# Gram stage with three multiplied blocks and one transposed block per batch

### What is the reference?

```python
def _L2_conv_ref(x, W, gamma):          # x: 8 batches, 256 channels, 16 x 16
    xf = x.reshape(b, c, h * w)
    convx = jnp.einsum('oc,bcn->bon', W, xf)
    xxT = jnp.einsum('bcn,bdn->bcd', xf, xf)
    o = jnp.einsum('bcd,bdn->bcn', xxT, convx)
    o = gamma[0] * o + xf
    return o.reshape(b, c, h, w)
...
x = x + _L2_conv_ref(_gn(x), L2_conv_W, L2_conv_gamma)
x = x + _L3_conv_ref(_gn(x), ...)       # eight experts, the top two of each token
```

### Which lines change?

The Gram matrix's blocks (0,0), (0,1) and (1,1) are multiplied. Block (1,0) is a transposition of the copied block (0,1), done by TensorE into the last quarter of bank 2 ahead of the output product of that batch, one iteration later. ScalarE copies the three multiplied blocks at once, and the fourth on its own after the next batch's `xt` copy. The output product takes its second half of the output rows first; its first half waits for the fourth block (`xx_low`), and so does the next Gram product.

```diff
-        xxt = e_ring[:, 1, :].rearrange("p (s n c) -> p s n c", s=2, n=2)
+        xxt = e_ring[:, 1, :].rearrange("p (s k c) -> p s k c", s=2, k=4)
+        XX_BLOCK = ((0, 1), (3, 2))
...
+        xx_low, xx_turned = sem("xx_low"), sem("xx_turned")
...
+            def lower_block(a):
+
+                act.wait_ge(xx_turned, a + 1)
+                nc.scalar.activation(xxt[:, a % 2, 3], ps[:, 2, 3 * P:4 * P], ACT.Copy).then_inc(xx_low, 1)
+
             for b in range(B + 1):
                 if b < B:
                     act.wait_ge(tr2_done, b + 1)
                     nc.scalar.activation(xt[:, b % 2], bank(b % 2), ACT.Copy).then_inc(xt_done, 1)
+                    if b >= 1:
+                        lower_block(b - 1)
                     act.wait_ge(xx_done, b + 1)
                     if b >= 2:
                         act.wait_ge(o_done, b - 1)
-                    nc.scalar.activation(xxt[:, b % 2], bank(2), ACT.Copy).then_inc(xx_out, 1)
+                    nc.scalar.activation(xxt[:, b % 2, 0:3], ps[:, 2, 0:3 * P].rearrange("p (k c) -> p k c", k=3), ACT.Copy).then_inc(xx_out, 1)
+                else:
+                    lower_block(B - 1)
...
                     pe.wait_ge(xx_out, a + 1)
                     pe.wait_ge(cx_out, a + 1)
+                    nc.tensor.transpose(ps[:, 2, 3 * P:4 * P], xxt[:, a % 2, XX_BLOCK[0][1]], ident[:]).then_inc(xx_turned, 1)
                     if a >= 1:
                         pe.wait_ge(x3_done, a)
-                    for o in range(H):
+                    for o in reversed(range(H)):
+                        if o == 0:
+                            pe.wait_ge(xx_low, a + 1)
                         for h in range(H):
-                            last = nc.tensor.matmul(ps[:, 4, o * N:(o + 1) * N], xxt[:, a % 2, h, o * P:(o + 1) * P],
+                            last = nc.tensor.matmul(ps[:, 4, o * N:(o + 1) * N], xxt[:, a % 2, XX_BLOCK[h][o]],
                                                     cx[:, a % 2, h, :], start=(h == 0), stop=(h == H - 1))
                     last.then_inc(o_done, 1)
                 if b < B:
                     pe.wait_ge(xt_done, b + 1)
                     if b >= 1:
-                        pe.wait_ge(xx_out, b)
+                        pe.wait_ge(xx_low, b)
                     for o in range(H):
                         for n in range(2):
-                            last = nc.tensor.matmul(ps[:, 2, o * C:(o + 1) * C], xt[:, b % 2, n, o * P:(o + 1) * P],
-                                                    xt[:, b % 2, n, :], start=(n == 0), stop=(n == 1))
+                            last = nc.tensor.matmul(ps[:, 2, o * C:o * C + (H - o) * P], xt[:, b % 2, n, o * P:(o + 1) * P],
+                                                    xt[:, b % 2, n, o * P:C], start=(n == 0), stop=(n == 1))
                     last.then_inc(xx_done, 1)
```

### Where does the old version spend its time?

One profiled execution on the slowest core, in us unless ns is written; L12 is line 12 of the kernel. 1 busy time (PEld: TensorE's weight loads), 2 busy tenths in 40 slices (PEclk: granted clock), 3 DMA queues, 4 the chain that ended last, 5 costly groups with the idle time before them and its releaser, 6 DMA issues.

```text
span 639.8 us, 12982 instructions
## 1 busy us (share of the span) xinstructions
PE 559.9 (88%) x4538; PEld 352.1 (55%) x4539; DVE 475.9 (74%) x845; ACT 322.3 (50%) x688; POOL 390.7 (61%) x244
## 2 busy tenths in 40 slices
PE   3997888999999999999999995889954999999955
PEld 1643455555555655555555552779842566555633
DVE  5657759999999999999999995675875333333326
ACT  2623765676766767676676763233232333333310
POOL 2200465999999999999999996330006466556430
PEclk9998898999999999999999998799965999999985
DMA  7120356332333233333433100000032222222229
GB/s 211 59 78 1 121 156 248 96 112 80 98 105 97 76 103 104 92 81 102 104 93 77 53 3 2 0 0 2 2 132 50 69 89 90 77 84 83 75 76 358
DMA packets 34251, 56.56 MB, mean 88 GB/s; under 512 B 8509, under 2 KB 21462, under 8 KB 34070
## 3 DMA queue, kind: packets, MB, share of 16 engines
q1 hardware_dynamic: 28870, 43.16, 22.8%
q0 software_dynamic: 3744, 10.39, 5.2%
q10 hardware_dynamic: 1584, 2.29, 1.0%
HBM read 38.43 MB, written 17.40 MB: 87 GB/s over the span
## 4 chain that ended last, share of the span: by engine, by line
POOL 41%; PE 32%; DVE 10%; issue 8%; DMA 4%; ACT 3%; another core or an unknown queue 1%; POOLq 1%; ACTq 0%; SPq 0%; DVEq 0%
POOL e_ring L378 40%; PE ps L1375 10%; PE ps L1391 5%; DVE stats L662 2%; PE ps L1329 2%; PE ps L1307 2%; PE ps L1320 2%; DMA x_hat<-pair_rows 1%; PE ps L1267 1%; PE ps L1383 1%; PE ps L1367 1%; PE ps L1144 1%; PE ps L1129 1%; PE ps L1278 1%
## 5 line engine op out<-in xcount | busy, mean ns | idle before, releaser
L378 POOL TENSOR_TENSOR e_ring<-e_ring,x_hat 128x1024 f32<-128x1024 f32 x128 | 272.9, 2135 | 29.1 <-ACT x_hat L550 16.6
L540 ACT ACTIVATE e_ring<-ps 128x1024 f32<-128x1024 f32 x128 | 131.2, 1025 | 88.1 <-PE ps L1213 88.1
L816 DVE TENSOR_REDUCE m_bf<-ps 128x128 bf16<-128x1024 f32 x128 | 155.4, 1214 | 4.4 <-PE ps L1204 4.4
L823 DVE TENSOR_REDUCE x_hat<-e_ring 128x128 f32<-128x1024 f32 x128 | 154.8, 1209 | 1.9 <-ACT e_ring L540 1.9
L1204 PE MATMUL ps<-q_stack,k_stack 72*128 72x128 bf16 x1024 | 134.7, 312 | 1.1 <-DMA k_stack<-qk_parts 1.1
L1204 PEld LDWEIGHTS ps<-q_stack,k_stack 72*128 72x128 bf16 x1024 | 100.2, 129 | 27.6 <-issue 25.1
L1213 PE MATMUL ps<-m_bf,ident_neg 128*128 128x512 bf16 x256 | 78.7, 389 | 15.9 <-DVE m_bf L816 8.1
L1227 PE MATMUL ps<-e_ring,v_slot 128*32 128x128 f32 x2048 | 85.3, 283 | 3.6 <-POOL e_ring L378 3.6
L1227 PEld LDWEIGHTS ps<-e_ring,v_slot 128*32 128x32 f32 x2048 | 49.7, 108 | 57.1 <-issue 52.6
L1375 PE MATMUL ps<-w_sb,e_ring 128*128 x156 | 75.7, 609 | 0.7 <-issue 0.5
L413 POOL DMA_INDIRECT pair_rows<-scratch,slot_y x39 | 38.6, 989 | 43.4 <-DVE scratch L1050 28.8
(11 more groups left out here) (156 smaller groups left out, 688.7 us busy)
## 6 DMA issues: line engine op xcount, KB each, us to landing
q_stack<-qk_parts SPq DMA_DIRECT2D x32, 288.0 KB
k_stack<-qk_parts SPq DMA_DIRECT2D x32, 288.0 KB
w_sb<-in_w13T_dram SPq DMA_DIRECT2D x16, 256.0 KB, 7.6
qk_parts<-e_ring SPq DMA_DIRECT2D x8, 384.0 KB, 3.2
qk_parts<-scratch SPq DMA_DIRECT2D x2, 1536.0 KB, 19.9
x_res<-in_x_dram SPq DMA_DIRECT2D x8, 256.0 KB, 3.9
w_sb<-in_w2T_dram SPq DMA_DIRECT2D x8, 256.0 KB, 7.7
token_rows<-work SPq DMA_DIRECT2D x4, 512.0 KB, 3.0
```

The source lines that it names most:

```text
L378: nc.gpsimd.tensor_tensor(ev, ev, view(x_hat, CH + (u % RS) * P, [[0, BQ], [1, P], [0, 2]]), ALU.mult).then_inc(norm_done, 1)
L540: nc.scalar.activation(e_ring[:, u % ER, :], score_banks(v), ACT.Exp).then_inc(exp_done, 1)
L816: nc.vector.tensor_reduce(m_bf[:, u % 2], by_position(score_banks(v).rearrange("p a c -> p (a c)")), AXY, ALU.max).then_inc(max_done, 1)
L823: nc.vector.tensor_reduce(s_sum[:, u % 2], by_position(e_ring[:, u % ER, :]), AXY, ALU.add).then_inc(sum_done, 1)
```

### How fast was the old version?

| what | before |
|---|---|
| time, median of 3 runs | 642.96 us (642.29 to 646.43) |
| the profiled execution's own time | 641.82 us |
| its span in the trace | 639.8 us |
| granted TensorE clock, mean | 0.939 |
| busy: PE / DVE / ACT / POOL | 559.9 / 475.9 / 322.3 / 390.7 us |
| 404 to 461 us, busy: PE / DVE / ACT / POOL | 53.92 / 37.57 / 18.53 / 10.00 us of 57 |
| ACT copy from PSUM, 128x256 (line 624), mean | 384 ns |
| ACT copy from PSUM, 128x512 (line 592), mean | 598 ns |

### What was expected?

TensorE was taken to limit the Gram stage from batch 3 on, VectorE and ScalarE before. Batch 8's product, 4.0 us late including carried delay, shifts the end: 642.96 + 4.0 = 647.0 us, range 643.8 to 650.0.

### Did it help?

The edit cost 0.72% of the run time.

| what | before | after |
|---|---|---|
| time, median of 20 runs each | 643.5 us (640.84 to 649.6) | 649.21 us (644.99 to 652.0) |
| ratio after to before | | 1.0072, 95% interval 1.0052 to 1.0092 |
| the profiled execution's own time | 641.82 us | 650.36 us |
| its span | 639.8 us | 648.3 us |
| granted TensorE clock, mean | 0.939 | 0.924 |

The change made the kernel slower by 0.72%, 4.6 us of 643.5; the medians differ by 5.7 us. Ten more runs later, beside 19 of the kernel before, gave 1.0071 (1.0031 to 1.011).

A forecast was written before the change was run, and what follows sets the result against it.

The forecast's parts named there:

- The saving: Gram stage on TensorE: halved records save about 0.40 us a batch, transposition takes back 0.12; 0.28 us net, about 2 us overall.
- The small copy: ScalarE's copy of the transposed block, estimated at 0.28 us from 0.60 for 512 columns and 0.384 for 256.
- Batch 2: Output product waits behind normalisation and xt copy, ending near 423.1 instead of about 420.1; residual add and batch 3 about 1.6 us later.
- Batches 4 and 6: Small copy ends near 434.1, second half of output product wants it at 433.5: 0.4 to 0.9 us stall each after the saving.
- Batch 8: Normalisation precedes the small copy; with 2.6 us carried delay the output product ends near 463.9, 4.0 us late.
- the sum's 4.0 us: Batch 8's output product lateness, carried through statistics, group norm, logits and routing to the end: 642.96 + 4.0 = 647.0 us.
- a danger outside the sum: TensorE stalls of over 2 us could cost granted clock and raise the time; no size given.

### Why was the prediction right in its time and not in all its steps?

The main cause: the output product waits for a 0.26 us copy that ScalarE reaches only after a group normalisation, and TensorE runs at half its clock behind the two longest of these waits, 2.37 us in batch 2 and 1.21 us in batch 8. With the same instructions, but the small copy ahead of the normalisation, the ratio was 0.9986 (0.9949 to 1.0022) instead of 1.0072 (1.0052 to 1.0092).

Forecast were 647.0 us from 642.96, a loss of 4.0 us, all of it waiting. Measured were 649.21 from 643.5, by the ratio a loss of 4.6 us, and within the forecast range. That the time agrees is partly luck, as the steps show. The Gram copy below is ScalarE's copy of the three multiplied blocks, the turn the transposition of the copied block; delays are counted from the start of the first Gram copy.

- **The saving, 0.28 us a batch and about 2 us in all: right.** The Gram product fell from 1.73 to 1.31 us and the turn takes 0.11 to 0.16 in an unbroken sequence. With nobody waiting for the small copy (the product then reads another block in its place) the stretch from the first Gram copy to the routing's tables was 1.67 us shorter than before.
- **The small copy, estimated 0.28 us: right,** 0.25 to 0.28.
- **Batch 2: the wait right, the clock behind it left out.** Forecast was the product held until the copy behind normalisation and `xt`, and VectorE's residual add, which waits for the product, about 1.6 us later. TensorE stood for 2.37 us there. With matmuls of no use filling that wait, so that the clock stayed at 1.00, the add came 1.60 us late; in the changed kernel, at half the clock, 2.55 us.
- **Batches 4 and 6, forecast 0.4 to 0.9 us of stall each: too large.** It was 0.33 us in batch 4 and 0.32 in batch 6. The forecast kept the old distance from an output product to the end of the normalisation that follows. ScalarE's share of that chain begins behind the Gram product and its copy, and both became shorter (1.73 to 1.31 us, 0.60 to 0.49), so the normalisation came earlier too.
- **Batch 8: the mechanism right, the wait too large.** Forecast was a product 4.0 us late, with 2.6 us of delay carried to it. The copy did stand behind the normalisation, and the product ended 4.6 us late; up to the last Gram copy the delay was 2.4. But 0.9 us of both is the half clock of batch 2, and 0.8 of the end that of batch 8. With both waits filled by matmuls the delay was 1.4 us up to the last Gram copy and 2.9 us at the product's end.
- **The term that failed is the sum's 4.0 us as pure waiting.** With TensorE filled during the two long waits the clock stayed up behind them, and the delay at the start of the routing's tables was 2.15 us, saving included, where the changed kernel had 7.51. The clock, which the forecast named as a danger outside the sum, was the larger term: 7.51 - 2.15 = 5.4 us in the traces, 4.4 of it behind batch 8. There the half product took 1.9 us for 1.1, the next logits 3.4 for 1.8, and the transpositions and matmuls of the next group norm followed at the same rate. About 0.6 of the 5.4 us lies in the last logits, which ran faster with the filling than before the change (2.96 us instead of 3.58), so some 2.8 us of waits and 4.7 us of clock is the fairer division. By the times, filling the waits gave a ratio of 1.0025 (0.9984 to 1.0066), whose interval overlaps the changed kernel's; the size of the clock's term rests on the traces. A wait sized too large and a clock left out of the sum partly cancelled: that is the luck in the time.

The page "TensorE: Matmul & The Clock Gate" of the Trainium skill, section "What's actually happening", says that "the default state is throttled, and activity releases the throttle". The traces agree: 0.52 and 0.54 granted behind the two waits, 1.00 with the same waits filled. But being busy did not always hold the clock: with the small copy ahead in all batches it fell in the middle of the transpositions behind batch 8, with TensorE busy for all of the 1.5 us before (1.00 granted there, 0.50 in the next 2.5 us).

What stays open: the traces differ by 7.5 us in this stretch, the kernels by 4.6 us by the ratio of their times, so the two traced executions (641.82 and 650.36 us) stand further apart than the kernels do. Both traces of the changed kernel show the same 76.8 us; of the kernel before there is one. The mean granted clock of whole executions points the same way: 0.925 over ten of the changed kernel, 0.931 over the 19 of the kernel before beside them, with a standard error of 0.002 on the difference.

It is also open what sets the moment at which the clock falls behind the last Gram copy. It fell in every kernel traced: 3.1 us behind that copy's start in both traces of the changed kernel, 5.6 us with nobody waiting for the small copy, 7.0 with the small copy ahead in all batches, 8.4 before the change, 11.6 with it ahead in the last batch alone and 11.7 with the waits filled (estimates from the granted clock of short stretches). That the wait brings the fall forward rests on these seven traces. No run has the clock fall of batch 2 apart from that of batch 8. With the copy moved ahead for the last batch alone the ratio was 1.0005 (0.9962 to 1.0048), which puts most of the loss there; the upper end of the interval would leave two thirds of it to the earlier batches.

### What carries over to other kernels?

When one engine's work is cut and a small job is handed to another, look up what stands ahead of that job in the other engine's order: here 0.26 us of copy stood behind a 1.1 us normalisation that itself waited for VectorE. Put the small job where its input is ready, ahead of work that waits for something else; that alone turned 1.0072 into 0.9986, which takes the loss away but is no gain clear of the noise. And price a new wait of TensorE twice: its length, and what follows at half the clock until it recovers.

### What did the runs show of the hardware?

- In batch 2 an idle time of 1.85 us ahead of the Gram product of the kernel before left the clock at 1.00; with the small copy ahead in all batches, 1.86 us left the matmuls at full pace (eight records in 1.57 us). After 2.37 us in the changed kernel the next matmuls ran at half, in two executions. In a third execution, with the small copy ahead for the last batch alone and the same 2.37 us in batch 2, the four records behind it still took 1.13 us and the clock fell about 1.1 us behind the wait (0.96 granted from 426.80 to 428.00, 0.50 from 428.00 to 430.40).
- Ahead of the last logits TensorE stood 2.64 us in the kernel before, and the clock fell within that wait (1.00 granted from 465.0 to 465.5 us, 0.50 from 466.0). With the two earlier waits filled it stood 2.65 us at the same place and kept the clock until about 0.7 us into the logits. The length of one wait alone did not decide it.
- The clock also fell with TensorE busy: with nobody waiting for the small copy it was busy from 460.6 to 467.8 us, and the grant went from 1.00 to 0.50 near 465.6.
- At batch 8 of the changed kernel no single gap was long: 0.58 and 1.21 us, with about 1.2 us of transposition and matmuls between. The clock halved all the same, about 0.2 us behind the second gap, in both executions; with 1.02 us of filling in the second gap it didn't fall there.
- At the half clock sixteen logits records of 8 columns took 3.56 to 3.59 us, and 1.85 to 1.95 at the full one, with the weight loads busy for about as long (1.97 us beside 1.85): matmuls of few columns run at half pace too.
